# Group-weight transposes moved behind the second shared down product in a FiLM-conditioned MoE feed-forward kernel

**Profiler page.** The page is one execution under the profiler, slowest core; times in us unless marked ns, Lnnn a source line. Parts: engine busy times, 40 slices in busy tenths (PEclk is TensorE's granted clock), DMA queues, the critical chain, the costliest instruction groups (busy, mean ns, idle before and its releaser), DMA issues.

```text
span 921.8 us, 15162 instructions
## 1 busy us (share of the span) xinstructions
PE 879.9 (95%) x3748; PEld 689.3 (75%) x3748; DVE 686.7 (75%) x1026; ACT 577.6 (63%) x940; POOL 354.6 (38%) x325
## 2 busy tenths in 40 slices
PE   4989889979999999999999999999999999999996
PEld 3766667657777877777777777777777777777874
DVE  6689987657777777777777777777677777777775
ACT  3566656566666666666666666666666666666663
POOL 4576666343333333333333333332433233322221
PEclk9899999999999999999999999999999999999999
DMA  6300001332333223322332233223322332222224
GB/s 211 117 24 23 23 23 36 122 110 72 76 109 100 78 71 113 96 75 77 113 94 73 70 114 95 70 70 114 95 70 70 114 95 70 70 75 70 72 88 161
DMA packets 39791, 78.77 MB, mean 85 GB/s; under 512 B 4640, under 2 KB 6048, under 8 KB 39776
## 3 DMA queue, kind: packets, MB, share of 16 engines
q1 hardware_dynamic: 39200, 78.43, 28.7%
q10 hardware_dynamic: 576, 0.17, 0.1%
HBM read 70.06 MB, written 8.52 MB: 85 GB/s over the span
## 4 chain that ended last, share of the span: by engine, by line
PE 80%; issue 5%; ACT 4%; POOL 4%; DVE 4%; DMA 1%; SPq 1%; DVEq 0%; POOLq 0%; ACTq 0%
PE ps L326 79%; POOL arena_r L1070 1%; POOL arena_r L1075 1%; ACT arena_r L547 1%; ACT L608 1%; POOL arena_f L1021 1%; ACT arena_f L582 1%; DVE arena_f L756 1%; DVE arena_f L807 1%; DMA packed_scratch<-arena_r 1%; DMA y<-in_xT 1%; ACT arena_f L608 0%; DVE arena_f L896 0%; ACT arena_f L547 0%; POOL arena_r L1025 0%
## 5 line engine op out<-in xcount | busy, mean ns | idle before, releaser
L547 ACT ACTIVATE arena_r<-arena_f 64x512 fp32r<-64x512 f32 (+4 forms) x490 | 302.7, 632 | 24.1 <-DVE arena_f L807 6.7
L326 PE MATMUL ps<-h_split,arena_r 128*128 (+3 forms) x1056 | 275.4, 400 | 2.8 <-DVE h_split L800 2.4
L326 PE MATMUL ps<-arena_r 128*128 128x512 f32 (+3 forms) x880 | 232.0, 402 | 10.6 <-DVE arena_r L783 5.0
L326 PEld LDWEIGHTS ps<-h_split,arena_r 128*128 128x128 f32 (+1 forms) x1056 | 196.9, 188 | 55.3 <-issue 4.4
L326 PEld LDWEIGHTS ps<-arena_r 128*128 128x128 f32 (+3 forms) x880 | 164.9, 190 | 53.4 <-issue 8.5
L326 PE MATMUL ps<-h_split,W_even 128*128 (+3 forms) x768 | 200.6, 396 | 0.5 <-ACT arena_f L547 0.3
L326 PEld LDWEIGHTS ps<-h_split,W_even 128*128 128x128 f32 (+1 forms) x768 | 141.6, 185 | 39.1 <-issue 2.2
L326 PE MATMUL ps<-arena_r,W_even 128*128 128x512 f32 (+4 forms) x640 | 164.6, 394 | 1.3 <-DVE arena_r L937 1.3
L1114 POOL TENSOR_TENSOR arena_f<-arena_f 128x512 f32<-128x512 f32 x64 | 82.8, 1293 | 187.8 <-ACT arena_f L691 187.8
L326 PEld LDWEIGHTS ps<-arena_r,W_even 128*128 128x128 f32 (+4 forms) x640 | 118.5, 185 | 31.1 <-issue 1.7
L547 ACT ACTIVATE arena_f<-ps 64x512 f32<-64x512 f32 (+2 forms) x96 | 55.1, 574 | 133.7 <-PE ps L326 117.8
(11 more groups left out here) (99 smaller groups left out, 900.2 us busy)
## 6 DMA issues: line engine op xcount, KB each, us to landing
arena_f<-soft_scratch SPq DMA_DIRECT2D x128, 256.0 KB, 3.5
arena_r<-packed_scratch SPq DMA_DIRECT2D x192, 48.0 KB
arena_f<-soft_scratch SPq DMA_DIRECT2D x64, 128.0 KB
raw<-in_raw SPq DMA_DIRECT2D x8, 996.0 KB, 5.0
y<-in_xT SPq DMA_DIRECT2D x8, 512.0 KB, 4.0
out_T<-y SPq DMA_DIRECT2D x8, 512.0 KB, 3.8
packed_scratch<-arena_r SPq DMA_DIRECT2D x24, 128.0 KB
scales<-in_scale SPq DMA_DIRECT2D x8, 368.0 KB, 4.0
```

The lines of the kernel that those rows point to most:

```text
L326: mm = pe.matmul(out, lhsT, rhs, start=first and n == 0, stop=last and n == len(parts) - 1)
L547: return act.activation(out, in_, ACT.Copy)
```

**Timings so far.**

| | before |
|---|---|
| time, median of 3 runs | 921.71 us (921.41 to 922.33) |
| time of the profiled execution | 923.62 us |
| its span in the trace | 921.8 us |
| PE busy | 879.9 us (95%) |
| DVE busy | 686.7 us (75%) |
| ACT busy | 577.6 us (63%) |
| POOL busy | 354.6 us (38%) |
| share of PE in the chain that ended last | 80% |
| granted TensorE clock, mean | 0.991 |

**Reference program.**

```python
h = relu(((n * x + x.sum(1)) * relu(cond @ W3 + b3)) @ W2 + b2)       # n = 32
scores = softmax(h @ gate_weight.T)
w_dense = top 6 of scores, else 0                                     # tokens x 64
flat = w_dense[:, inv_mapping]                                        # tokens x 8 groups x 8
scalar = flat.sum(-1)
soft = softmax(where(flat == 0, -1e9, flat), axis=-1)
outs = [expert_f(h, soft[:, f]) for f in range(8)]                    # low-rank adapters weighed by soft
sh = silu(h @ sh_gate_W.T) * (h @ sh_up_W.T) @ sh_down_W.T            # 352 inner columns: blocks of 96, 128, 128
out = x + sum_f(outs[f] * scalar[:, f]) + sh
```

**Change tried.** The middle chunks (1 to 6) get the order that the last chunk already has: the transposes of the group weights come behind `shared_down(c, 1)` instead of in front of it. The first chunk has none, and the last is as before. Nothing else is touched.

```diff
                 shared_up(c, 2)
                 shared_down(c, 0)
-                if not first and not last:
-                    groups_to_rows(c - 1)
                 shared_down(c, 1)
-                if last:
+                if not first:
                     groups_to_rows(c - 1)
                 pe.wait_ge(wn_ok, c + 1)
                 pe.wait_ge(lg_ok, c + 1)
```

**After the run.** Run time stayed within half a per cent, down by 0.3%.

The kernel after takes 919.25 us (median of 17 runs, 918.02 to 922.02); the kernel before, in runs on the same chips, 922.20 us (median of 17, 920.82 to 926.26). The ratio is 0.997 with a 95% interval of 0.9961 to 0.998: by the ratio 2.8 us faster, by its interval 1.8 to 3.6 us.

A forecast was written before the change was run, and what follows sets the result against it. In chunks 1 to 6 the prediction took a loop through VectorE's work, lines 881 to 807, and the up product as the bound; six gains of 0.25 to 0.29 us gave 921.7 - 1.6 = 920.1 us, between 918.6 and 921.7.

The forecast's parts named there:

- the freed time stops at the next wait, for VectorE's multiplication: Chunks 1 to 6: of about 1.5 us freed each, most is lost waiting for line 807 before the next up product.
- the loop shrinks by 0.25 to 0.29 us a chunk, six times: Chunks 1 to 6: the next up product starts 0.29 us sooner, shortening VectorE's loop; six chunks give 1.5 to 1.7 us.
- a release put at 0.05 us: Start of TensorE's up product behind line 807: about 0.05 us after its end, so at about 98.29 instead of 98.58.
- VectorE's chain, taken to have a fixed length: VectorE's work from line 881 to line 807, without idle time in the chunk shown; line 881 follows from the up product.
- the way to the other side: Later transposes delay ScalarE's row copy and its queue some 0.3 us in six chunks: about 923.5 us; slower by over 0.2%: 0.09.

**Why the prediction was right in its range and wrong in its mechanism.**

The measured 919.25 us lies in the range 918.6 to 921.7, and the direction was right. The gain was 2.8 us where 1.6 was forecast, and it does not come from where the forecast put it: six equal gains in the middle chunks were forecast, and there was next to none. That the time fell in the range is luck, for two gains that were not forecast took the place of one that did not come. The outcome "faster by over 0.2%", which came by the measured 0.30%, had been given 0.35, less than "within 0.2%" with 0.56.

**The main cause** is the changeover from chunk 6 to chunk 7. There VectorE has no sums of a next chunk to make, the multiplication that the next up product needs is done before TensorE asks for it, and filling TensorE's wait with the down product really shortens the path: 18.52 us between the up products instead of 19.60 in a chunk without a clock fall, 1.1 us (with the old order kept in chunk 6 and no fall there it was 19.79 us with chunks 1 to 5 alone moved, and 19.64 us with the waits filled). With the new order in chunk 6 alone the kernel was 0.23% faster than before (0.1% to 0.36%); in chunks 1 to 5 alone 0.05%, which its interval doesn't tell from none. With one useless reduction of 1.2 us put in front of that multiplication in the last chunk, the whole change was worth 0.07% (interval -0.07% to 0.21%) and not 0.30%. By the times this changeover may be worth up to 1.7 us (920.78 us with the added reduction against 919.09 us, on one chip, for a kernel that has only this move and a filled wait elsewhere); by the traces it is 1.1 to 1.3 us.

**Step: the freed time stops at the next wait, for VectorE's multiplication.** Right for chunks 1 to 5: the wait of 1.56 us became two, of 0.20 and 0.96 us. The prediction took chunk 6 for one more of the same kind, though the code shows that the sums are skipped in the last chunk. That is the term that it left out.

**Step: the loop shrinks by 0.25 to 0.29 us a chunk, six times.** Wrong, and the trace of the kernel before could have shown it: over the whole span TensorE has 80% of the chain that ended last, but in this phase, from 40 us to the last changeover at 156.88 us, no matmul stands in it (about 30% of it is time that the profile doesn't explain). The distance of the up products was 19.60 to 19.64 us before, where the clock didn't fall, and 19.64 to 19.66 us after; only the first changeover gave 0.2 us. The up product did start sooner behind the multiplication (0.15 instead of 0.34 us; a release put at 0.05 us had been forecast), but VectorE's chain, taken to have a fixed length, grew by as much: the subtraction of the group maxima went from 2.23 to 2.44 us in the same chunk. Its length is not its own. It runs beside a GpSimd instruction, the low part of the next chunk's scaled input, and ends 0.28 us behind it, before and after. From the end of the multiplication to the end of that GpSimd instruction it was 8.80 us before (98.24 to 107.04) and 8.82 us after (97.55 to 106.37): a second path, by ScalarE and GpSimd, that TensorE's order doesn't touch, sets the distance. That this GpSimd instruction is in the loop is shown by cutting it from 2.43 to 0.75 us: VectorE's fell from 2.44 to 0.72 us and the distance from 19.65 to about 18.65 us. By which of the instructions behind it the loop goes on, VectorE's subtraction or others that the cut also lets start sooner, is read from the trace and not shown by a run. The multiplication of line 837, for which TensorE waited, is held in the same way (2.35 us beside another GpSimd instruction, ending 0.29 us behind it, and 0.42 us in the last chunk); no run shortens that one.

The Trainium skill, page "SBUF — State Buffer", section "Who interferes with whom", says that a VectorE instruction with two SBUF inputs contends with a GpSimd instruction that reads SBUF, because its second input comes through the read interface that the two engines share, and that this is an exclusive lock. The traces agree: in the kernel after GpSimd started first (103.94 against 104.21 us), and VectorE ended 0.28 us behind it. In chunk 1 of the kernel before VectorE started first (46.27 against 46.63 us), and took 0.42 us.

**What the prediction did not have: the clock.** In the profiled execution of the kernel before TensorE's granted clock fell twice to its lower level behind the 1.56 us wait (0.66 and 0.72 in the stretches, 1.5 and 1.3 us lost); in that of the kernel after, with the wait split, it stayed at 1.00 in that part. Filling the wait with useless matmuls in the old order took the falls out of the trace too and made the kernel 0.13% faster (interval -0.01% to 0.26%). That the falls go is seen in the traces. It is not one execution's chance either: the mean granted clock of each execution, over its whole span, had a median of 0.991 in 29 executions of the kernel before on one chip and in 23 on another, 0.993 in 12 with the wait filled, and 0.994 in 17 of the kernel after. What the falls are worth in time is not settled: about 1.2 us by the filled wait; and with the added reduction in the last chunk, which leaves the new order and so the higher clock (0.994) in place, only 0.6 us of gain remained (-0.6 to 1.9). The last changeover (1.1 us), the first (0.2 us) and 1.2 us for the clock add up to 2.5 us of the 2.8. With the wait filled in chunks 1 to 5 and the move made in chunk 6 alone, the ratio was 0.9974 (0.9959 to 0.9988) against 0.997 for the whole change, so nothing else is needed, though the upper end of that interval lies 1.7 us above the whole change.

**Step: the way to the other side.** The strongest way to a slower kernel was to be a ScalarE copy held up by the later transposes. It was not: it starts 0.80 us behind the start of the transposes before and 0.81 us after, and the transposes start 0.05 and 0.06 us behind the end of line 837 (835 after).

**What to carry to other kernels.**

When work is moved into a wait, follow the freed time to the next wait in every kind of iteration, the first and the last too: here nearly all that the order itself gains lies in the one chunk where another engine had less to do. Before a chain on VectorE is taken as a fixed length, look for an instruction in it that is far longer than the same one elsewhere (2.4 us beside 0.42 us) and see whether it ends together with one on GpSimd; then the path may run through GpSimd. Read the chain that ended last in the stretch that is changed, and not over the whole span: here the one had no matmul, the other had 80%. A wait on TensorE may be worth shortening even where the chain doesn't shorten, if the clock rows show a fall behind it.

**What the runs showed of the hardware.**

- A VectorE subtraction of 128x256 took 2.2 to 2.4 us beside a GpSimd instruction of 2.4 us and 0.72 us beside one of 0.75 us; each time it ended about 0.28 us behind GpSimd's. Where it started first, in chunk 1, it took 0.42 us. A VectorE multiplication of the same size (line 837) took 2.34 to 2.37 us in the six chunks in which it ran beside a GpSimd subtraction of 2.4 us, and 0.42 us in the last chunk.
- TensorE's granted clock fell behind 4 of 10 waits of 1.52 to 1.56 us in the first phase (2 of 5 in the kernel before, 2 of 4 with chunk 6 alone moved, 0 of 1 with chunks 1 to 5 moved), in a stretch where it was otherwise busy. In five traces with no such wait there (the kernel after, the two filled ones, the one with sums in the last chunk and the one with GpSimd's instruction cut) it stayed at 1.00 from 40 to 160 us, with single waits of up to about 1.0 us. A fall lengthened a chunk by 1.3 to 1.6 us.
